# A four-layer cross-attention kernel: softmax sums by matmul, row-tile copies exchanged between engines, weights folded earlier

**Profiler page.** The page is one execution under the profiler, slowest core; times in us unless marked ns, Lnnn a source line. Parts: engine busy times, 40 slices in busy tenths (PEclk is TensorE's granted clock), DMA queues, the critical chain, the costliest instruction groups (busy, mean ns, idle before and its releaser), DMA issues.

```text
span 2244.6 us, 33100 instructions
## 1 busy us (share of the span) xinstructions
PE 1759.1 (78%) x11160; PEld 1005.9 (45%) x11160; DVE 1516.1 (68%) x2619; ACT 1004.7 (45%) x1522; POOL 819.5 (37%) x397
## 2 busy tenths in 40 slices
PE   4999997699989795776766666775866888887887
PEld 2666665456656542333333333333343344444344
DVE  2566663155545535999999999994328887888872
ACT  3666664255656432444434444443244443343441
POOL 3000130000000002666666666663024755675642
PEclk8999997589999896778878877876878999999997
DMA  2101050000000002000000000000000000000000
GB/s 77 43 29 55 27 138 1 14 15 15 27 15 29 15 0 64 9 28 27 2 28 28 0 28 28 0 14 0 2 27 27 1 15 14 14 14 14 0 0 4
DMA packets 13971, 49.97 MB, mean 22 GB/s; under 512 B 2373, under 2 KB 5494, under 8 KB 13736
## 3 DMA queue, kind: packets, MB, share of 16 engines
q1 hardware_dynamic: 10088, 39.11, 5.3%
q0 software_dynamic: 3776, 9.50, 1.5%
HBM read 42.24 MB, written 6.37 MB: 22 GB/s over the span
## 4 chain that ended last, share of the span: by engine, by line
PE 39%; issue 25%; DVE 25%; ACT 6%; DMA 3%; DVEq 1%; POOL 1%; ACTq 0%; POOLq 0%; SPq 0%
DVE m L1947 6%; PE TR L733 6%; PE PS L717 5%; DVE VV L1951 5%; PE PS L832 4%; PE PO L751 3%; DVE NAT L1786 3%; DMA NAT<-in_ctx 2%; ACT ST L1315 2%; PE PS L1181 2%; PE PS L686 2%; DVE ST L1837 2%; PE PS L681 2%; PE PO L858 2%; PE PM L1169 2%
## 5 line engine op out<-in xcount | busy, mean ns | idle before, releaser
L1947 DVE MAX8 m<-VV 128x8 f32<-128x750 f32 x336 | 303.9, 932 | 16.8 <-DVE VV L1951 4.5
L556 POOL TENSOR_SCALAR ST<-ST,limit 128x1500 f32<-128x1500 f32 x56 | 227.6, 4065 | 237.6 <-DVE limit L1991 229.5
L987 PE MATMUL PS<-KTT,QP 128*128 128x500 f32 x336 | 236.5, 861 | 67.6 <-DVE nb L1974 66.4
L733 PE MATMUL TR<-ident,ST 112*125 112x112 f32 x1536 | 235.6, 286 | 29.2 <-ACT ST L1324 22.5
L456 POOL TENSOR_TENSOR QP<-ACC,hm 128x672 f32<-128x672 f32 x16 | 20.8, 1306 | 613.9 <-PE PS L717 465.7
L733 PEld LDWEIGHTS TR<-ident,ST 112*125 112x125 f32 x1536 | 199.7, 192 | 97.1 <-issue 64.7
L1951 DVE MATCH_REPLACE8 VV<-m,VV 128x750 f32<-128x750 f32 x224 | 206.2, 924 | 0.0
L1315 ACT ACTIVATE ST<-ST,least_r 112x1500 f32<-112x1500 f32 x128 | 196.7, 1537 | 11.0 <-DVE least_r L1676 9.7
L560 POOL TENSOR_TENSOR ST<-ST 128x1500 f32<-128x1500 f32 x56 | 188.2, 3360 | 16.1 <-POOL ST L556 16.1
L1461 ACT ACTIVATE ST<-PS 128x1500 f32<-128x1500 f32 x56 | 79.6, 1421 | 255.2 <-PE PS L987 255.2
L832 PE MATMUL PS<-QP,KTT 128*125 128x448 f32 (+1 forms) x416 | 187.6, 587 | 4.6 <-ACT ST L1391 3.8
(11 more groups left out here) (319 smaller groups left out, 3131.5 us busy)
## 6 DMA issues: line engine op xcount, KB each, us to landing
NAT<-in_ctx SPq DMA_DIRECT2D x24, 750.0 KB
CT<-ctx_transposed SPq DMA_DIRECT2D x16, 750.0 KB, 4.4
ctx_transposed<-CT SPq DMA_DIRECT2D x8, 750.0 KB, 3.3
big<-in_L_ffn_W POOLq DMA_DIRECT2D x2, 2048.0 KB, 16.5
big<-in_L_ffn_We POOLq DMA_DIRECT2D x2, 1024.0 KB, 7.2
ST<-in_L_xattn_Wkv POOLq DMA_DIRECT2D x1, 1024.0 KB, 5.8
ST<-in_mask_1x1xSxS_ik SPq DMA_DIRECT2D x2, 328.1 KB
wo<-in_L_xattn_Wo POOLq DMA_DIRECT2D x1, 512.0 KB, 14.6
```

Of the source, the lines that this page charges most:

```text
L556: pool.tensor_scalar(P[:, k % 2, :], SC[:, k % 2, :], limit[:, k % 2:k % 2 + 1], None, ALU.is_ge).then_inc(S("reached"), 1)
L733: mm = pe.transpose(TR[0:CK, (k + r) % 2, m * PAIR:(m + 1) * PAIR], RP[0:PAIR, k % RING, c * CK:(c + 1) * CK], ident[0:PAIR, 0:PAIR])
L987: mm = pe.matmul(PS[:, n, 0:500], QP[:, par, 128 * j:128 * j + 128], KTT[:, par, n * 500:(n + 1) * 500], start=True, stop=True)
L1947: return mark(dve.max(into[:, 8 * r:8 * r + 8], of))
```

**Starting point.**

| what | before |
| --- | --- |
| median of three runs (lowest to highest) | 2242.49 us (2236.07 to 2247.24) |
| the profiled execution: its time, its span | 2246.58 us, 2244.6 us |
| busy over the span: TensorE, VectorE, ScalarE, GpSimd | 1759.1, 1516.1, 1004.7, 819.5 us |
| first layer's row tiles, 60 to 440 us: TensorE, VectorE, ScalarE | 335.25, 202.19, 209.37 us of 380 |
| second layer's row tiles, 520 to 850 us: the same | 297.29, 160.56, 171.96 us of 330 |
| top-k layer, 950 to 1560 us: the same, and GpSimd | 417.78, 560.04, 258.86, 384.47 us of 610 |
| last layer, turning of the sums (L867), 128 passes | 14.3 us on TensorE |
| last layer, GpSimd's largest group (L625), 64 additions | 140.2 us, 2191 ns each |

**Task.**

```python
xn = _layernorm(x, ln1_w, ln1_b)             # x: the context, 8 x 1500 x 128
latn = _layernorm(latents, ln2_w, ln2_b)     # 8 x 56 x 128
q = latn @ Wq                                # 128 x 1024
kv = jnp.concatenate([xn, latn], axis=1) @ Wkv
k, v = jnp.split(kv, 2, axis=-1)
q, k, v = heads(q), heads(k), heads(v)       # 16 heads of 64
weight = einsum('bhld,bhnd->bhln', q * scale, k * scale)
weight = softmax(weight, axis=-1)
out = einsum('bhln,bhnd->bhld', weight, v)
return out.transpose(0, 2, 1, 3).reshape(b, l, 1024) @ Wo
```

**Patch.** The sums of the exponentials become matmuls with a one-column weight of ones; chunk c goes to column group c % 4 of the fourth score bank, and the score ring has three banks instead of four. ScalarE copies the four partial sums out, one matmul adds and spreads them, and VectorE takes the reciprocal of the spread sums. GpSimd keeps copies only; the scaling of the normalised context moves to VectorE. Chunk maxima are taken two chunks at a time. In the first two layers VectorE copies out the turned context and the keys, ScalarE the values (the reverse of before), and context loads are double-buffered. The last layer's weights are loaded, turned and folded two heads at a time during the third layer.

```diff
-        return (self.skip + self.k - 1) % 4, self.base + self.k
+        return (self.skip + self.k - 1) % 3, self.base + self.k
...
+        NATS = [NAT[:, :, :], flat[0:CK, SPARE:SPARE + CH * D].rearrange("p (c d) -> p c d", c=CH)]
+        CTS = {0: [CT[:, :], CT[:, :]], 1: [CT[:, :], flat[:, SPARE:SPARE + NK]]}
...
+            def weights3(b):
+
+                stand(sp, S("w3_turned"), b + PRIME)
+                sp.dma_start(W3r[:, 0, :], A["L3_xattn_Wq"][:, bass.ds(b * D, D)]).then_inc(S("w3_in"), 16)
+                sp.dma_start(W3r[:, 1:3, :], A["L3_xattn_Wkv"].rearrange("p (a n) -> p a n", a=2)
+                             [:, :, bass.ds(b * D, D)]).then_inc(S("w3_in"), 16)
+                stand(sp, S("w3_folded"), b + PRIME)
+                sp.dma_start(W3o, A["L3_xattn_Wo"][bass.ds(b * D, D), :]).then_inc(S("w3o_in"), 16)
+
...
+            context(0, NATS[0], "nat_in00")
+            sp.wait_ge(S("w_raw"), 16 * len(RAWS))
+            sp.wait_ge(S("mask_made"), 1)
+            sp.wait_ge(S("tw_ready"), len(RAWS))
+            context(1, NATS[1], "nat_in01")
+            save(0)
+            with sp.Fori(0, NB // 2 - 1) as i:
+                for par in (1, 0):
+                    b = 2 * i + (2 - par)
+                    stand(sp, S("nat_used0"), b + PRIME)
+                    context(b + 1, NATS[1 - par], f"nat_in0{1 - par}")
+                    save(b)
...
+            link(pool.memset(pick[:, :], 0.0))
+            for i in range(4):
+                link(pool.affine_select(out=pick[:, :], in_=pick[:, :], compare_op=ALU.not_equal, fill=1.0,
+                                        base=-QUAD * i, pattern=[[0, 128]], channel_multiplier=1))
...
-            def values3(b, par, step):
-
                 if not isinstance(b, int):
                     stand(pool, S("weighed3"), 2 * b - 2 + WEIGHED)
                 pool.tensor_copy(V3[0:NQ, par, CH, :], LN_[:, bass.ds(b, 1), :].rearrange("p a d -> p (a d)"))\
...
-                pool.tensor_tensor(V3[0:CK, par, 0:CH, :], NAT[:, :, :],
-                                   w1B[0:CK, :].rearrange("p (a d) -> p a d", a=1).to_broadcast([CK, CH, D]),
-                                   ALU.mult).then_inc(S("pool_step"), 1)
...
-            def sums3(u, up, step):
-
-                pool.wait_ge(S("exp_made3"), 3 * u + 1)
-                pool.tensor_tensor(PSUMS[:, :, :], SU[0:CK, up, 0:2, :], SU[0:CK, up, 2:4, :], ALU.add)\
-                    .then_inc(S("pool_step"), 1)
-                for k, c in enumerate((4, 6, 8, 10)):
...
+                pool.tensor_copy(V3[0:CK, par, 0:CH, :], NAT[:, :, :]).then_inc(S("v3_ready"), 1)
...
                     pe.wait_ge(S("exp_made3"), 3 * u + p + 1)
                     cs = [4 * p, 4 * p + 1, 4 * p + 2, 4 * p + 3] + ([CH] if p == 2 else [])
                     for c in cs:
-                        mm = pe.matmul(o[:, 0:UNIT], V3[0:size(c), par, c, :], SU[0:size(c), up, c, :],
-                                       start=(c == 0), stop=(c == chunks - 1))
+                        pe.matmul(o[:, 0:UNIT], V3[0:size(c), par, c, :], SU[0:size(c), up, c, :],
+                                  start=(c == 0), stop=(c == chunks - 1))
+                    for c in cs:
+                        at = QUAD * (c % 4)
+                        mm = pe.matmul(PS[at:at + 1, 3, 0:UNIT], ones[0:size(c), 0:1], SU[0:size(c), up, c, :],
+                                       start=(c < 4), stop=(c == CH or 9 <= c < CH))
                     if p == 2:
                         mm.then_inc(S("weighed3"), 1)
 
-                def sums_turn(u):
-
-                    pe.wait_ge(S("sums_made3"), u + 1)
-                    for i in range(4):
-                        mm = pe.matmul(TR[0:PAIR, 0, i:i + 1], SUMS[:, i * PAIR:(i + 1) * PAIR], ones[0:CK, 0:1],
-                                       start=True, stop=True)
-                    mm.then_inc(S("sums_turned3"), 1)
-
                 def sums_spread(u):
 
-                    pe.wait_ge(S("sums_diag"), u + 1)
-                    pe.matmul(TR[:, 0, 0:UNIT], ones[0:PAIR, :], DG[:, :, :], start=True, stop=True)\
+                    pe.wait_ge(S("sums_out3"), u + 1 + PRIME)
+                    pe.matmul(TR[:, 0, 0:UNIT], pick[:, :], SB, start=True, stop=True)\
                       .then_inc(S("sums_spread3"), 1)
...
                     part(0)
                     if not drain:
-                        if not first:
-                            pe.wait_ge(out_made, u - 1 + PRIME)
                         maxima_turn(u, s % 2)
                         if s % 2 and not last:
                             first_scores_wait(ring.base + ring.k, bn)
@@ -914,22 +914,18 @@
                         maxima_spread(u)
                         scores(2)
                         scores(3)
-                        if complete:
-                            pe.wait_ge(out_made, 2 * (b - 1) + 2 + PRIME)
-                    if not first:
-                        if drain:
-                            pe.wait_ge(out_made, u - 1 + PRIME)
-                        sums_turn(u - 1)
+                    if drain:
+                        pe.wait_ge(S("tail3"), NB - 1 + PRIME)
+                    if not second:
+                        sums_spread(u - 2)
                     part(1)
-                    if not first:
-                        sums_spread(u - 1)
                     scores(4)
                     scores(5)
-                    if not drain and complete:
-                        pe.wait_ge(S("rb_out"), u)
-                        project(b - 1)
                     scores(6)
                     scores(7)
+                    if not drain and complete:
+                        pe.wait_ge(out_made, u - 1 + 2 * PRIME)
+                        project(b - 1)
...
+                def turn_weights(b):
+
+                    pe.wait_ge(S("w3_in"), 32 * (b + 1))
+                    if not (isinstance(b, int) and b == 0):
+                        pe.wait_ge(S("tail2"), b + PRIME)
+                    pe.wait_ge(S("k_ready2"), 3 * min(b + 2, NB) if isinstance(b, int) else 3 * (b + 2))
+                    for a in range(3):
+                        mm = pe.transpose(PS[:, 3, a * D:(a + 1) * D], W3r[:, a, :], ident[:, :])
+                    mm.then_inc(S("w3_turned"), 1)
+
+                def fold_weights(b):
+
+                    pe.wait_ge(S("w3_out"), b + 1)
+                    pe.wait_ge(S("w3o_in"), 16 * (b + 1))
+                    for a in range(2):
+                        of = slice(a * DH3, (a + 1) * DH3)
+                        pe.matmul(PS[:, 3, a * D:(a + 1) * D], W3T[of, 0, :], W3T[of, 1, :], start=True, stop=True)
+                        pe.matmul(PS[:, 3, (2 + a) * D:(3 + a) * D], W3T[of, 2, :], W3o[of, :],
+                                  start=True, stop=True).then_inc(S(("w3_half", "w3_folded")[a]), 1)
+                        if a == 0:
+                            stand(pe, S("w3_half"), b + 1)
...
+                    if j == 0 and not (isinstance(b, int) and b == 0):
+                        fold_weights(b - 1)
                     if j in (1, 2, 3) and not (isinstance(b, int) and b == NB - 1):
                         keys(i, k // NT + 1, j - 1)
+                    if j == NT - 1:
+                        turn_weights(b)
...
-            pe.wait_ge(S("w_l3"), 32)
-            pe.wait_ge(S("w_l3s"), 16 * 5)
-            for i in range(24):
-                if i >= 4:
-                    pe.wait_ge(S("w3t_ready"), i - 3)
-                else:
-                    pe.wait_ge(S("moe_done"), 2)
-                pe.transpose(PS[:, i % 4, 0:128], W3r[:, i * 128:(i + 1) * 128], ident[:, :])\
-                  .then_inc(S("w3t_ps"), 1)
-            pe.wait_ge(S("w3t_ready"), 24)
-            for h in range(NH):
-                lo_, j = (h % 2) * DH3, h // 2
-                if h >= 2:
-                    pe.wait_ge(S("gm_ready"), 2 * (h - 1))
-                pe.matmul(PS[:, h % 2, 0:D], W3T[lo_:lo_ + DH3, j * 128:(j + 1) * 128],
-                          W3T[lo_:lo_ + DH3, 1024 + j * 128:1024 + (j + 1) * 128],
-                          start=True, stop=True).then_inc(S("gm_ps"), 1)
-                pe.matmul(PS[:, 2 + h % 2, 0:D], W3T[lo_:lo_ + DH3, 2048 + j * 128:2048 + (j + 1) * 128],
-                          wo3[lo_:lo_ + DH3, j, :], start=True, stop=True).then_inc(S("gm_ps"), 1)
-            pe.wait_ge(S("gm_ready"), 2 * NH)
...
-                    if what and what[0] in ("ct", "kt", "zt"):
+                    if what and what[0] in ("v", "zt"):
...
+                    def sums_out():
+
+                        act.wait_ge(S("weighed3"), u + WEIGHED)
+                        if not (isinstance(u, int) and u == 1):
+                            act.wait_ge(S("sums_spread3"), u - 1)
+                        act.activation(SB, PS[:, 3, 0:UNIT], ACT.Copy).then_inc(S("sums_out3"), 1)
...
-                    if what and what[0] in ("v", "y"):
```

(179 more changed lines are left out.)

108 lines of the change are left out of this document (43 added, 65 removed).

**Effect.** Slower: a run takes 1.3% more time than it did.

The changed kernel takes 2271.43 us (median of four runs, 2266.83 to 2278.39), against 2243.97 us for the kernel before, measured beside it: a ratio of 1.013, 95% interval 1.0093 to 1.0168. It is slower by 1.3%. The profiled execution has a span of 2276.7 us, against 2244.6 us before.

A forecast was written before the change was run, and what follows sets the result against it. The prediction took TensorE, at about 500 us, to bound the last layer. From 2242 us it took 47 for that layer, 20 for folding weights early and 8 for the first two layers: 2167 us, range 2105 to 2215.

The forecast's parts named there:

- TensorE becomes the limit, with fewer waits: Last attention layer: TensorE needs about 500 us and bounds the layer, put at 502 us, with fewer waits between engines.
- The waits for VectorE: Last layer: TensorE and VectorE wait for each other; with GpSimd's additions gone, fewer such waits were expected.
- The sum matmuls: Last layer: 208 more TensorE matmuls of 448 columns, overlapping in four column groups, 68 us in all instead of 177.
- the strongest way to a slower kernel: Last layer: one-column matmuls do not overlap, TensorE gains 163 us, time about 2300 us; chance of slower 0.09.
- GpSimd's hold on VectorE: Last layer: GpSimd's additions of exponentials slow VectorE; without them its busy time falls from 430.63 to about 330 us.
- The reciprocal over 448 columns: Last layer: new work for VectorE, counted within its estimated 330 us of busy time, without a price of its own.
- Size of the last layer's gain: Last attention layer: falls from 549 to 502 us, a gain of about 47 us.
- Folding the weights early: Top-k layer: folding the last layer's weights there removes a serial stretch of copies, load and matmuls, about 20 us.
- The first two layers: Layers one and two, near TensorE's limit: earlier loads and exchanged copies give about 8 us.

**Why the prediction was wrong.**

The forecast was 2167 us, 75 us faster; measured was 2271.43 us, 27.5 us slower. **The main cause is the score ring of three banks.** TensorE's fourth score matmul of a unit waits until ScalarE has copied the first one out of its bank: fifteen stops of 3.52 us and one of 0.85 us in the last layer, 53.6 us in all. With ScalarE's first two score copies moved ahead of its exponentials, and nothing else altered, the wait fell to 3.6 us and the time to 2192.76 us, 78.7 us less, which turns the 1.3% loss into a gain of 2.3%. Taking the fourth bank from the old kernel alone, without any other part of the change, made it 84.7 us slower.

Point by point:

- **"TensorE becomes the limit, with fewer waits"** is the step that failed. It was the limit: leaving out nine of thirteen sum matmuls took 44.3 us of work and 42.2 us of time from the stage. But its idle time in the last layer was 87.0 us, not the few microseconds that a stage of 502 us with 500 us of work implies. The waits for VectorE went as forecast (55.1 us at the turning of the maxima became at most 3.7, in part perhaps because the change also moves a wait from there), and the new wait of 53.6 us for ScalarE took their place. The diff showed the ring shrinking from four to three, and four scores standing ahead of the second third of the value matmuls; the prediction did not follow who frees the first bank.
- **The clock was left out.** The wait cost more than itself. When it was removed by ScalarE's order, TensorE's busy time for the same 1732 instructions fell from 503.51 to 471.08 us while the granted clock rose from 0.93 to 0.98: 32.4 us beside the 50.2 us of idle time.
- **The sum matmuls** were put at 68 us by the overlap of the first layers' column groups; they cost 58.2 us. The overlap, whose failure was named as the strongest way to a slower kernel, held: the kernel came out slower, which had been given a chance of 0.09, but not in the way that was named.
- **GpSimd's hold on VectorE** was read rightly: joining the maxima fell from 2488 to 625 ns, VectorE's busy time from 430.19 to 346.72 us (about 330 was estimated). The reciprocal over 448 columns was named without a price; it took 2957 ns each, 47.3 us in all.
- **Size of the last layer's gain:** 47 us were forecast. Without the bank's wait the layer took 507.9 us against 545.9 us before, a gain of 38.0 us. That it comes near the forecast's 502 us is in part luck, by two errors that offset each other: TensorE worked 471.08 us, at a clock of 0.98, where about 500 were forecast, and stood idle for 36.8 us where next to nothing was.
- **Folding the weights early** was put at 20 us. The stretch ahead of the last layer became 18.4 us shorter, but the top-k layer, where the folding went, grew by 12.1 us; VectorE's waits there for the copied scores rose from 19.1 us (once) to 39.7 us (nine times). That the folding makes these waits is argued from the traces; no run took it alone.
- **The first two layers** were put at 8 us. Their row tiles gained 17.6 us, but the first score came 4.7 us later and the top-k layer began 6.6 us later after them: 6.3 us net in this trace. In two of three other traces with the same code there, the row tiles took 7 to 8 us less than here.

Of the 104 us between forecast and measurement, 78.7 us went when the wait was taken away by ScalarE's order alone. What the forecast put too high in the last layer (9 us), in the folding (13.7 us net) and in the first two layers (1.7 us) makes 24.4 us more.

**What to carry to other kernels.**

When a change takes a buffer out of a ring, count the producers' steps until the first buffer comes free and look at what stands between them on the consumer's in-order queue: here one exponential that waited for another engine. If one step must wait, move work that does not need it ahead of it. Moving one matmul, or two copies, was worth 67.7 and 78.7 us; what the whole change then gained over the kernel before was 37.9 and 48.8 us. And look at the granted clock before pricing a recurring stop of TensorE by its length alone: here 50.2 us of idle time went together with 32.4 us of busy time.

**What the hardware showed unexpectedly.**

A wait of TensorE can slow what comes after it. Windows of the changed kernel around one of its 3.52 us stops for a score bank: the 3.8 us before it, the stop, and the 6.5 us after it (stretch; its length; busy time of TensorE, of its weight loads, VectorE, ScalarE and GpSimd; granted clock; DMA).

```profile
1956.20:1960.00 3.80, 3.80 (x16) 1.71 (x12) 1.97 (x3) 0.00 (x0) 0.00 (x0) 1.00 0.00 0
1960.00:1963.50 3.50, 0.05 (x1) 0.00 (x0) 3.29 (x2) 2.11 (x3) 0.00 (x0) 1.00 0.00 0
1963.50:1970.00 6.50, 6.43 (x16) 2.94 (x20) 3.24 (x2) 3.02 (x5) 0.00 (x0) 0.74 0.00 0
```

The clock was full (2.4 GHz) until the stop. Of the 6.5 us after it, whose mean is 0.74, it stood at 0.50 (1.2 GHz) from 1964.5 to 1966.5 us and at 1.00 again from 1967.5 us on. It does not follow every stop: one unit earlier the same stop of 3.52 us was followed by a clock of 1.00. Of the fifteen stops of this length, two were followed by 6.4 us at 1.00, and thirteen by 6.4 us at 0.55 to 0.77; before the first of these thirteen the clock was at 0.63 already, before the others at 1.00.

```profile
1928.30:1931.00 2.70, 2.65 (x7) 1.43 (x8) 0.70 (x1) 2.46 (x4) 0.00 (x0) 1.00 0.00 0
```

The Trainium skill, page "TensorE: Matmul & The Clock Gate", section "HAM oscillation — how this bites in real kernels", describes the clock falling anew at each of the stretches in which a loop waits for DMA. This trace agrees for twelve of the fifteen stops, which are waits for ScalarE. With the stops taken away by ScalarE's order, 32.4 us of busy time went as well.

Four matmuls with one-column weights in four column groups (eight passes of 448 columns) took 0.93 us, where eight passes over the full width took 3.17 us, both at a clock of 1.00 in the kernel with ScalarE's two copies moved ahead: 3.4 times as fast. The five of a unit's last part took 1.77 us in the changed kernel, so the fifth, which comes back to the first group with nothing beside it in the others, cost nearly as much as the four before it:

```profile
2084.35 1.77 PE L867 MATMUL PS<-ST,ones 125*1 125x448 f32 x10
```
